# Moving a small transpose and a small product to earlier places in TensorE's order

### What is the reference?

```python
def _L0_xattn_ref(x, y, Wq, bq, Wk, bk, Wv, bv, W1, b1, W2, b2):
    q = (x @ Wq + bq).reshape(B, N, 16, 16)
    k = (y @ Wk + bk).reshape(B, M, 16, 16)
    v = (y @ Wv + bv).reshape(B, M, 16, 16)
    scores = jnp.einsum('bnhd,bmhd->bhnm', q, k) * 0.25
    attn = jax.nn.softmax(scores, axis=-1)
    out = jnp.einsum('bhnm,bmhd->bnhd', attn, v).reshape(B, N, 256)
    h = jax.nn.relu(out @ W1 + b1)
    return h @ W2 + b2
...
    x = x + jnp.tanh(g_xattn[0]) * _L0_xattn_ref(_layernorm(x, axis=-1), ctx_768, ...)
    x = x + jnp.tanh(g_ffn[0]) * _L0_ffn_ref(_layernorm(x, axis=-1), ...)
    x = x + jnp.tanh(g_xattn[1]) * _L1_xattn_ref(_layernorm(x, axis=-1), ctx_768, ...)
    x = x + jnp.tanh(g_ffn[1]) * _L1_ffn_ref(_layernorm(x, axis=-1), ...)
```

### What was edited?

In TensorE's list, `transpose_x(b + 2)` goes from behind the transposes "nat" of the attention output to ahead of them, and `queries(b + 2)` from behind the transposes "oT" to ahead of them. Nothing is added or removed, and the other engines' lists stay.

```diff
@@ -1022,6 +1022,8 @@
                         values(0)
                     if b in HOSTS[:-1]:
                         expert_product(b, 0)
+                    if project:
+                        transpose_x(b + 2)
                     if finish:
                         pe.wait_ge(o_free, t + 1)
                         if t == 0:
@@ -1030,21 +1032,19 @@
                         for g in range(4):
                             last = nc.tensor.transpose(bank(7, 4, 128, parts=S)[:, g, :], oTp[:, g, :], ident[:])
                         last.then_inc(tail_full, 1)
-                    if project:
-                        transpose_x(b + 2)
                     if b == B:
                         own_keys(0, 0, 1)
                     if b == B - 1:
                         tscores(b, 1)
                     if peak:
                         scores(b + 1, 1)
+                    if project:
+                        queries(b + 2)
                     if finish:
                         open_tail("oT")
                         for k in range(2):
                             last = nc.tensor.transpose(bank(7, 2, S)[:, k, :], o[:, 128 * k:128 * k + 128], ident[0:S, 0:S])
                         last.then_inc(tail_full, 1)
-                    if project:
-                        queries(b + 2)
                     if project:
                         values_of(b + 2, 0)
                     if b == B:
```

### What did one profiled run look like?

One profiled execution on the slowest core, in us unless ns is written; L12 is line 12 of the kernel. 1 busy time (PEld: TensorE's weight loads), 2 busy tenths in 40 slices (PEclk: granted clock), 3 DMA queues, 4 the chain that ended last, 5 costly groups with the idle time before them and its releaser, 6 DMA issues. The chain is left out here.

```text
span 481.7 us, 10750 instructions; the slowest of 8 cores (478.1 to 481.7 us)
## 1 busy us (share of the span) xinstructions
PE 440.7 (91%) x4213; PEld 379.8 (79%) x4213; DVE 317.6 (66%) x668; ACT 210.1 (44%) x447; POOL 125.2 (26%) x210
## 2 busy tenths in 40 slices
PE   7866879999999999999999899999997998988896
PEld 7755868888888878889888788887876878975675
DVE  4686428878777787787877688777512245996432
ACT  5331416364463745636446374562541231304440
POOL 7333004423132342324313222130101012610000
PEclk9987569999999999999999899999998997989999
DMA  4267996658657444575766744646501060000000
GB/s 130 70 154 174 177 209 146 187 135 227 172 127 202 144 132 116 133 192 137 188 195 162 196 113 122 164 117 186 165 18 72 1 197 2 0 2 0 1 0 18
DMA packets 47768, 58.83 MB, mean 122 GB/s; under 512 B 8854, under 2 KB 42342, under 8 KB 47718
## 3 DMA queue, kind: packets, MB, share of 16 engines
q1 hardware_dynamic: 46886, 57.51, 46.3%
q10 hardware_dynamic: 832, 0.63, 0.5%
HBM read 30.28 MB, written 0.20 MB: 63 GB/s over the span
## 5 line engine op out<-in xcount | busy, mean ns | idle before, releaser
L681 DVE TENSOR_REDUCE mx<-psum 100x4 f32<-100x1444 f32 (+1 forms) x72 | 106.5, 1488 | 19.1 <-PE psum L889 19.1
L529 ACT ACTIVATE prob<-psum 128x800 f32<-128x800 f32 x96 | 75.5, 844 | 31.6 <-PE psum L910 31.6
L910 PE MATMUL psum<-qstack,kstack 128*128 128x200 f32 x384 | 60.1, 295 | 1.9 <-ACT prob L529 1.4
L954 PE MATMUL psum<-e 128*128 128x256 f32 x224 | 56.1, 395 | 2.6 <-DMA e<-in_w 2.6
L910 PEld LDWEIGHTS psum<-qstack,kstack 128*128 128x128 f32 x384 | 52.2, 199 | 6.4 <-ACT prob L529 5.2
L954 PEld LDWEIGHTS psum<-e 128*128 128x128 f32 x224 | 41.6, 195 | 9.7 <-DMA e<-in_w 3.0
L841 PE MATMUL psum<-wctx,cparts 128*128 128x256 f32 (+1 forms) x255 | 46.4, 315 | 0.8 <-issue 0.7
L841 PE MATMUL psum<-cparts,wctx 128*128 128x362 f32 x180 | 39.8, 355 | 1.3 <-DVE klo L652 1.3
L841 PEld LDWEIGHTS psum<-wctx,cparts 128*128 128x128 f32 x255 | 37.2, 198 | 2.3 <-issue 1.1
L928 PE MATMUL psum<-prob,v 128*32 128x100 f32 x1536 | 38.2, 258 | 0.0
L928 PEld LDWEIGHTS psum<-prob,v 128*32 128x32 f32 x1536 | 34.6, 114 | 2.5 <-issue 0.7
(11 more groups left out here) (234 smaller groups left out, 748.5 us busy)
## 6 DMA issues: line engine op xcount, KB each, us to landing
kstack<-khi SPq DMA_DIRECT2D x128, 90.5 KB, 3.2
e<-in_w1T SPq DMA_DIRECT2D x16, 512.0 KB, 4.2
e<-in_w SPq DMA_DIRECT2D x16, 512.0 KB, 5.8
qstack<-qhi SPq DMA_DIRECT2D x128, 50.0 KB, 2.0
ctx<-in_ctxT SPq DMA_DIRECT2D x17, 361.0 KB, 3.7
kstack<-klo SPq DMA_DIRECT2D x64, 90.5 KB, 2.9
qstack<-qlo SPq DMA_DIRECT2D x64, 50.0 KB, 2.0
xs<-in_x SPq DMA_DIRECT2D x1, 1200.0 KB
```

What stands on the lines that cost most here:

```text
L529: nc.scalar.activation(prob[:, mc, 8 * h:8 * h + 8, :].rearrange("p (g j) s -> p g (j s)", g=2), psum[:, 2 * h:2 * h + 2, 0:4 * S], ACT.Ex ...
L681: nc.vector.reduce_max(mx[:, 8 * c + 2 * q + a:8 * c + 2 * (q + heads):2], psum[0:S, q:q + heads, 0:M], AX.X).then_inc(quad_free, 1)
L910: last = nc.tensor.matmul(bank(2 * h + q // 2, 4 * S)[:, 2 * S * (q % 2):2 * S * (q % 2) + 2 * S], kstack[:, b % 2, h, q, chunk[mc]], qsta ...
L954: last = nc.tensor.matmul(bank(bk, D), e1[:, e % 2, k, 128 * mo:128 * mo + 128], e2[:, e % 2, k, :], start=k == 0, stop=k == 3)
```

### What were the times without the change?

| before | |
|---|---|
| time, median of 3 (lowest, highest) | 485.11 us (484.04, 487.91) |
| the profiled execution's own time | 483.48 us |
| its span on the slowest core | 481.7 us |
| TensorE matmuls busy | 440.7 us (91%) |
| VectorE busy | 317.6 us (66%) |
| ScalarE busy | 210.1 us (44%) |
| GpSimd busy | 125.2 us (26%) |
| stretch of 220 to 260 us: TensorE, VectorE busy, of 40.00 us | 39.34, 31.60 us |
| granted clock of TensorE in that stretch | 1.00 |

### What did the forecast say?

TensorE was taken to bound the steps that change; shifts cancel in eleven steps and some 0.2 us a step is kept in 6 and 11, so 485.1 less 0.4 gives 484.7 us, range 482.3 to 486.5.

### What happened to the run time?

Run time went down by 0.54%.

The kernel after took 483.28 us (median of 20 runs, 480.19 to 512.06), the kernel before 485.88 us (20 runs, 482.25 to 505.26). The ratio is 0.9946 with a 95% interval of 0.9922 to 0.997: 0.54% faster, or 2.6 us. The ratio leaves out runs in a slower state of the chip, 512.06 and 505.26 us among them.

A forecast was written before the change was run, and what follows sets the result against it.

The forecast's parts named there:

- the shift cancels in the eleven steps with an expert product: Third round of scores: 0.29 us won from oT's wait, 0.27 us delay of the maxima; start stays at about 249.88.
- The delay of nat: Transposing x ahead of nat on TensorE delays nat, the reciprocal, o and the maxima by the transpose's turn, 0.27 us.
- a few hundredths: Time allowed for the signal between the end of VectorE's maxima, 249.83, and the third round's start, about 249.88.
- its strongest way to end slower: TensorE restarts later after waiting for the maxima: 0.15 us a step over thirteen steps, 2 us, and 487 us.
- 0.32 us of slack: Before the change, second round's maxima end at 249.56, the third round of scores starts at 249.88.
- steps 6 and 11 by their order: Steps without an expert product, where nat doesn't set o: some 0.2 us a step kept.
- steps 6 and 11 priced by the waits in them alone: First round's maxima already hold the second round there, 0.7 us each; some 0.2 us a step estimated as kept.
- the sum of 0.4 us: Whole forecast gain: 485.1 less 0.4, and 484.7 us, with the eleven expert-product steps cancelling.
- From that round on everything should run as it did: From the third round of scores on, everything was expected to run as before.
- The rival: The maxima don't bind the third round, the whole 3.8 us is won: 481.3 us; no chance of its own given.

### Why the time was right and the account of it was not

**The main cause.** The forecast was 484.7 us, 0.4 less than the 485.1 of before. The kernel became 2.6 us faster (ratio 0.9946) since TensorE's clock no longer falls to half in the two steps that have no expert product, 6 and 11. Of 16 such steps on the eight profiled cores, six were stretched before, mostly from 18.5 to 23.1 us at a granted clock of 0.50, and none after. Two runs show it. With the new order in these two steps alone the ratio was 0.9947, all of the gain. With the old order kept everywhere and three small unread products put into the idle time of each of the two, no step was stretched and the ratio was 0.9917 (0.9886 to 0.9948).

The Trainium skill, in "TensorE: Matmul & The Clock Gate", section "What's actually happening", says that a gate on the clock passes half or all of it by how busy TensorE has been lately. The trace agrees as to the two levels: 1.00, and then 0.50 behind a stretch in which TensorE was busy 2.64 of 4 us.

**Right: the shift cancels in the eleven steps with an expert product.** The prediction said that moving the queries would fill TensorE's wait for o, the normalised attention output (0.29 us), that moving the transpose of x ahead of "nat", the transposes of the attention output, would delay VectorE's maxima about as much, and that the third round of scores would start where it had. It starts 5.07 us behind the expert product in both kernels. The wait for o fell from 4.2 to 0.5 us, and the wait for the maxima rose from 1.4 to 4.7. A step with an expert product took 20.35 us before and after. Each half alone shows its sign: with the queries moved alone such a step took 20.24 us in place of 20.35, and with the transpose moved alone 20.53. With the whole change in the eleven steps and not in the other two, nothing was gained (ratio 1.005).

**Two terms in it were mis-sized, and made up for each other.** The delay of nat was put at the transpose's whole turn, 0.27 us; it was 0.17 (nat starts 2.00 us behind the expert product in place of 1.83). The third round was given a few hundredths to start behind the maxima; it took 0.15 us (maxima end 251.07, scores start 251.22). The prediction had named this very 0.15 us as its strongest way to end slower, 2 us in all. It came true and cost nothing, since 0.17 and 0.15 add up to just the 0.32 us of slack that the maxima had before. That part of the forecast held by luck.

**Small: steps 6 and 11 by their order.** The prediction kept 0.2 us a step there. Where the clock stayed at 1.00 they went from 18.47 to 18.36 us, 0.1 each.

**Wrong: steps 6 and 11 priced by the waits in them alone.** That is the step which failed, and with it the sum of 0.4 us. "From that round on everything should run as it did" held for the eleven steps with an expert product; for the two without one the prediction had no term for the clock. The half clock that followed those waits was the larger cost: in the profiled execution before, these stretches cost five times 4.6 us and once 1.6, which is 24.6 us over eight cores or 3.1 us a core. The time asked, 483.28 us, was within the stated range of 482.3 to 486.5 only because the effect left out is small against the whole: the gain was 2.6 us where 0.4 was forecast. That is luck. A hint was there: the stretch from 260 to 300 us of the slowest core had a granted clock of 0.87 between stretches at 1.00, and I took it as given rather than as something the change could touch.

**The rival** was that the third round would not have to wait for the maxima, and all of the wait for o, 3.8 us, be won. It fell with the length of the steps with an expert product, which stayed at 20.35 us.

**What stays open.** Which of the short waits matters is not shown. The counts, from one profiled execution of each kernel, point to the last of them, 0.21 us for o, but it alone doesn't decide. The profiles of kernels that keep the 0.21 us wait for o behind the long wait in steps 6 and 11, with nothing else filled in, have 19 of 48 such steps stretched (6 before, 6 with the change in the other steps alone, 7 with the transpose moved alone). Those in which the queries cover it have 2 of 48 (none after, 1 with the change in the two steps alone, 1 with the queries moved alone). With unread products in the waits it was 0 of 32, though one of these two kernels kept the 0.21 us. Why the same waits bring the clock down on some cores and not on others is open as well. Open too is why the change in the eleven steps alone was slower, as their length explains 0.2 us of about 2.4; the mean span of a core grew by 0.7.

### What carries over to other kernels?

Look for the steps in a loop that lack a piece of work which the others have: there several short waits come together, and the clock may fall behind them and stretch the matmuls that follow (the 16 products by W1 took 3.73 us at 0.50 and 2.03 at 1.00). Compare the length of the same step on all cores and its granted clock before pricing waits one by one; a step that is longer on some cores than on others may be a cost of the clock or, as in the first step here, of a late transfer. The granted clock tells them apart, and a few unread products in the idle time show what the clock costs. And work that is moved ahead to fill one wait delays what it passes: check whether the producer of the next wait is among that. Here moving only the queries, which pass no such producer, made a step with an expert product 0.11 us shorter than moving both.

### What did the runs show of the hardware that was not expected?

The clock falls on some cores and not on others at the same program and the same step: in the execution before, step 11 was stretched to 23.1 us on cores 1, 2, 3 and 7, and took 18.4 to 18.5 on cores 0, 4 and 5, though all had the same three waits. Why is open. And little idle time came ahead of it: waits of 0.46, 0.69 and 0.21 us, none over 0.7, and then about 10 us at half clock (on core 2, from about 269 to 279 us). In the kernel with the transpose moved alone, core 1 in step 6 was busy 1.73 and 1.06 of 2 us each, and then stood at 0.50:

```profile
164.00:166.00 2.00, 1.73 (x34) 0.99 (x22) 2.00 (x3) 0.95 (x3) 1.93 (x3) 1.00 0.64 256
166.00:168.00 2.00, 1.06 (x10) 0.81 (x11) 1.97 (x4) 0.21 (x1) 0.86 (x1) 1.00 0.03 8
168.00:170.00 2.00, 2.00 (x15) 1.78 (x14) 1.30 (x2) 0.12 (x1) 0.50 (x1) 0.55 0.66 209
170.00:172.00 2.00, 2.00 (x12) 1.69 (x12) 1.25 (x1) 0.88 (x2) 1.29 (x2) 0.50 0.65 184
```
